# Mixture buffers of their own for the feed-forward keys and receptance, with bank assignment and order of every engine laid anew

**Profile.** The page is one execution under the profiler, slowest core; times in us unless marked ns, Lnnn a source line. Parts: engine busy times, 40 slices in busy tenths (PEclk is TensorE's granted clock), DMA queues, the critical chain, the costliest instruction groups (busy, mean ns, idle before and its releaser), DMA issues.

```text
span 1122.0 us, 15669 instructions
## 1 busy us (share of the span) xinstructions
PE 982.4 (88%) x4160; PEld 614.9 (55%) x4160; DVE 955.9 (85%) x2185; ACT 863.6 (77%) x1585; POOL 903.8 (81%) x862
## 2 busy tenths in 40 slices
PE   2689698999999999999999999999999999879505
PEld 1337274656657474756566574757565564646303
DVE  3854999999999999999999999999999899667561
ACT  3766779889797979798897979797897979464603
POOL 0221999989898989989898989899898989878880
PEclk9889899999999999999999999999999999889756
DMA  6120010111101111111111011111111100111001
GB/s 195 38 57 1 19 38 1 38 39 39 38 20 20 57 20 38 37 38 38 37 38 31 26 19 56 19 38 38 38 39 38 18 22 19 19 38 20 19 0 39
DMA packets 38317, 38.72 MB, mean 35 GB/s; under 512 B 2660, under 2 KB 37864, under 8 KB 38248
## 3 DMA queue, kind: packets, MB, share of 16 engines
q1 hardware_dynamic: 29800, 29.58, 8.3%
q0 software_dynamic: 8448, 8.39, 4.9%
HBM read 29.58 MB, written 8.39 MB: 34 GB/s over the span
## 4 chain that ended last, share of the span: by engine, by line
ACT 25%; POOL 25%; DVE 20%; issue 17%; PE 9%; SPq 1%; DMA 1%; DVEq 0%; POOLq 0%; ACTq 0%
POOL prod L349 18%; DVE psum L1644 7%; ACT n L482 5%; PE psum L893 4%; ACT hidden L617 4%; POOL prod L327 4%; DVE stat L1418 3%; ACT v_dh L586 2%; DVE psum L1585 2%; ACT xr L507 2%; DVE x L1593 2%; ACT rr L544 2%; DVE pp L1516 1%; POOL prob L336 1%; ACT e L540 1%
## 5 line engine op out<-in xcount | busy, mean ns | idle before, releaser
L327 POOL TENSOR_TENSOR prod<-q,kv_ctx 128x256 f32<-128x256 f32 (+5 forms) x448 | 360.0, 847 | 65.5 <-ACT q L482 65.5
L349 POOL TENSOR_TENSOR prod<-prob,v_dh 128x256 f32<-128x256 f32 (+3 forms) x256 | 384.3, 1705 | 17.5 <-ACT prob L592 17.5
L893 PE MATMUL psum<-xk,w_key 128*128 128x512 f32 x512 | 230.6, 604 | 14.0 <-DVE xk L1481 14.0
L1644 DVE TENSOR_REDUCE psum<-prod 128x64 f32<-128x256 f32 (+3 forms) x256 | 192.1, 819 | 50.1 <-POOL prod L349 49.9
L947 PE MATMUL psum<-w_val,hidden 128*128 128x256 f32 x1024 | 226.3, 379 | 0.0
L947 PEld LDWEIGHTS psum<-w_val,hidden 128*128 128x128 f32 x1024 | 193.5, 190 | 32.6 <-issue 7.6
L1615 DVE TENSOR_REDUCE score<-prod 128x16 f32<-128x256 f32 (+5 forms) x448 | 175.7, 467 | 11.7 <-POOL prod L327 11.7
L893 PEld LDWEIGHTS psum<-xk,w_key 128*128 128x128 f32 x512 | 97.6, 193 | 131.1 <-issue 120.4
L442 ACT ACT_TABLE_LOAD x96 | 123.2, 1283 | 2.6 <-PEq L1803 0.9
L907 PE MATMUL psum<-ident,n 128*128 128x128 f32 x384 | 60.0, 290 | 69.4 <-ACT n L482 58.1
L907 PEld LDWEIGHTS psum<-ident,n 128*128 128x128 f32 x384 | 46.9, 148 | 100.1 <-issue 70.0
(11 more groups left out here) (97 smaller groups left out, 1785.7 us busy)
## 6 DMA issues: line engine op xcount, KB each, us to landing
x_in<-in_x SPq DMA_DIRECT2D x16, 512.0 KB, 3.5
kv_ctx<-in_ctx SPq DMA_DIRECT2D x16, 512.0 KB, 4.5
x<-in_x POOLq DMA_DIRECT2D x16, 512.0 KB, 5.8
out<-x SPq DMA_DIRECT2D x16, 512.0 KB, 3.2
w_key<-in_wkey SPq DMA_DIRECT2D x1, 1024.0 KB
w_val<-in_wval SPq DMA_DIRECT2D x1, 1024.0 KB
w_v<-in_v SPq DMA_DIRECT2D x2, 256.0 KB
w_k<-in_wk SPq DMA_DIRECT2D x1, 256.0 KB, 3.6
```

What stands on the lines that cost most here:

```text
L327: ins = pool.tensor_tensor(o, a, b, ALU.mult)
L349: ins = pool.tensor_tensor(o, ph[:, HB * n:HB * n + HB, 0:keys].unsqueeze(2).to_broadcast(shape), vh[:, :, 0:keys].unsqueeze(1).to_broadca ...
L893: mm = pe.matmul(to[:, :], w[:, fi, P * f:P * f + P], src[:, fi, :], start=(fi == 0), stop=(fi == CH - 1))
L1644: ins = dve.tensor_reduce(bank[SUM_BANK][:, row:row + HB * HD], src, AX.X, ALU.add)
```

**Old kernel.**

| | before |
|---|---|
| median of 3 runs | 1121.16 us (1119.32 to 1122.7) |
| profiled execution, its own time | 1123.83 us |
| its span | 1122.0 us |
| PE, busy | 982.4 us (88%) |
| DVE, busy | 955.9 us (85%) |
| POOL, busy | 903.8 us (81%) |
| ACT, busy | 863.6 us (77%) |
| matmuls of the keys (L893, w_key), mean | 604 ns, 512 of them |
| matmuls of the values (L947), mean | 379 ns, 1024 of them |
| ACT table loads | 96, 123.2 us |

**Computes.**

```python
h  = layer_norm(layernorm(x), ln1_w, ln1_b); hh = time_shift(h)
xk, xv, xr = (h * m + hh * (1 - m) for m in (att_tmk, att_tmv, att_tmr))
k, v, sr = xk @ Wk.T, xv @ Wv.T, sigmoid(xr @ Wr.T)
y1 = layernorm(x) + (sr * wkv(time_decay, time_first, k, v)) @ Wo.T
h  = layer_norm(y1, ln2_w, ln2_b); hh = time_shift(h)
xk, xr = h * ffn_tmk + hh * (1 - ffn_tmk), h * ffn_tmr + hh * (1 - ffn_tmr)
x  = x + y1 + sigmoid(xr @ Wrec.T) * (square(relu(xk @ Wkey.T)) @ Wval.T)   # 256 -> 1024 -> 256
x  = x + attention_over_16_heads_of_each_token(layernorm(x), ctx)           # causal over heads, 16 wide
x  = x + (gelu((layernorm(x) @ U1) @ V1 + b1) @ U2) @ V2 + b2               # rank 64
```

**Modification.** Two new buffers, `xk2` and `xr2`, hold the feed-forward mixtures. With them, the banks and the order of the operations within a step are assigned anew on PE, DVE, ACT and POOL, with the waits that follow from it; a few operations move into the step before or after (the transposes of the first norm, some of the attention's key mixture, the third and fourth key projections). The operations themselves, their shapes and their number stay.

```diff
-        xk, xv, xr = (sb(n, [P, CH, W]) for n in ("xk", "xv", "xr"))
+        xk, xv, xr, xk2, xr2 = (sb(n, [P, CH, W]) for n in ("xk", "xv", "xr", "xk2", "xr2"))
...
-        TR1_BANK = [4, 7]
-        K_BANK = [1, 6]
-        V_BANK = [7, 4]
-        R_BANK = [3, 2]
-        O_BANK = [3, 0]
-        TR2_BANK = [7, 6]
+        TR1_BANK = [7, 4]
+        K_BANK = [3, 1]
+        V_BANK = [7, 2]
+        R_BANK = [6, 0]
+        O_BANK = [7, 4]
+        TR2_BANK = [7, 2]
         REC_BANK = [3, 0]
-        KEY_BANK = [1, 6, 4, 3, 7, 0, 4, 6]
-        VAL_BANK = [1, 3]
+        KEY_BANK = [4, 3, 2, 3, 6, 0, 6, 7]
+        VAL_BANK = [2, 1]
         TR4_BANK = [4, 0]
-        U1_BANK, DOWN_BANK = 0, 4
-        LOW_BANK = [0, 6, 1, 1]
-        HIGH_BANK = [1, 7, 0, 0]
-        Y_BANK = [7, 2]
+        U1_BANK, DOWN_BANK = 0, 1
+        LOW_BANK = [4, 0, 4, 4]
+        HIGH_BANK = [3, 1, 3, 3]
+        Y_BANK = [2, 6]
...
-                share_before(xk, f, TR2_BANK[f], 3).then_inc(gk_done, 1)
+                share_before(xk2, f, TR2_BANK[f], 3).then_inc(gk_done, 1)
...
-                share_before(xr, f, TR2_BANK[f], 4).then_inc(gr_done, 1)
+                share_before(xr2, f, TR2_BANK[f], 4).then_inc(gr_done, 1)
...
-                token_major(bank[REC_BANK[s]], s, xr, w_rec, rec_mm)
+                token_major(bank[REC_BANK[s]], s, xr2, w_rec, rec_mm)
...
-                feature_major(bank[KEY_BANK[j]], j, w_key, xk, key_mm)
+                feature_major(bank[KEY_BANK[j]], j, w_key, xk2, key_mm)
...
-                add_now(xk, f, TR2_BANK[f], 3).then_inc(xk2_done, 1)
+                add_now(xk2, f, TR2_BANK[f], 3).then_inc(xk2_done, 1)
...
-                add_now(xr, f, TR2_BANK[f], 4).then_inc(xr2_done, 1)
+                add_now(xr2, f, TR2_BANK[f], 4).then_inc(xr2_done, 1)
```

More of the change, by code:

```diff
@@ L395, in step @@
                     add_aa(i - 2, 1)
+                if on(3):
+                    add_x(i - 3, 1 - p)
                 if on(4):
@@ L626, in step @@
             def step(i, p, on):
-                if on(3):
[L628 to L632, removed]
+                if on(1):
+                    if on(2):
+                        act.wait_ge(r_mm, upto(i - 2, 2))
+                    att_before_r(i - 1, 0)
+                if on(1):
+                    if on(2):
+                        act.wait_ge(v_mm, upto(i - 2, 2))
+                    att_before_v(i - 1, 0)
+                    att_before_v(i - 1, 1)
+                if on(5):
+                    copy_qT(i - 5)
+                if on(1):
+                    att_before_r(i - 1, 1)
+                if on(3):
+                    square(i - 3, 0)
                 if on(3):
@@ L661, in step @@
                     relu(i - 3, 5)
+                    square(i - 3, 3)
+                    square(i - 3, 4)
+                if on(1):
+                    use_table(EXP_SET)
+                    back_ratio(i - 1, 1 - p)
+                if on(4):
+                    use_table(EXP_SET)
+                    probabilities(i - 4, 1)
+                if on(3):
+                    use_table(GELU_SET)
+                    gate_of_rec(i - 3, 0)
                 if on(3):
@@ L726, in step @@
                     use_table(EXP_SET)
-                    both_rstd(i)
+                    both_ln(i)
+                if on(1):
+                    split_rise(i - 1, 0)
+                if on(1):
+                    use_table(EXP_SET)
+                    exp_e1(i - 1, 0)
                 if on(3):
@@ L733, in step @@
                     rstd_of(3, i - 3)
+                if on(0):
+                    use_table(EXP_SET)
+                    both_rstd(i)
+                if on(3):
                     normalise_3(i - 3, 1 - p)
+                if on(1):
+                    use_table(EXP_SET)
+                    exp_e2(i - 1, 0)
+                    below_ceiling(i - 1, 0)
                 if on(4):
@@ L740, in step @@
                     rstd_of(4, i - 4)
+                if on(1):
+                    split_rise(i - 1, 1)
+                if on(1):
+                    use_table(EXP_SET)
+                    exp_bonus(i - 1, 0)
+                if on(1):
+                    use_table(EXP_SET)
+                    exp_e2(i - 1, 1)
+                    below_ceiling(i - 1, 1)
                 if on(4):
@@ L819, in step @@
                     gelu(i - 4, 3)
+                if on(2):
+                    if on(3):
+                        act.wait_ge(rec_mm, upto(i - 3, 2))
+                    ffn_before_r(i - 2, 0)
                 if on(4):
@@ L860, in step @@
                     gelu(i - 4, 7)
[L861 to L869, removed]
                 if on(0):
                     normalise_1(i, p)
+                if on(1):
+                    use_table(GELU_SET)
+                    gate_of_r(i - 1, 1)
                 if on(2):
@@ L877, in step @@
                     relu(i - 2, 0)
-                if on(1):
-                    use_table(GELU_SET)
-                    gate_of_r(i - 1, 1)
+                if on(3):
+                    use_table(EXP_SET)
+                    probabilities(i - 3, 0)
                 if on(2):
-                    square(i - 2, 0)
-            drive(act, step, step, step, lambda: use_table(GELU_SET))
+                    if on(4):
+                        act.wait_ge(down_mm, upto(i - 4, 4, 1))
+                    elif on(3):
+                        act.wait_ge(val_mm, upto(i - 3, 9, 3))
+                    relu(i - 2, 1)
+                if on(0):
+                    if on(1):
+                        act.wait_ge(k_mm, upto(i - 1, 2))
+                    att_before_k(i, 0)
+            drive(act, step, step, step, lambda: use_table(EXP_SET))
         @block.tensor
@@ L1032, in step @@
                     elif on(4):
-                        pe.wait_ge(x2_done, upto(i - 4, 2, 1))
-                    project_val_first(i - 3, 0)
+                        pe.wait_ge(rec_gate, upto(i - 4, 2, 1))
+                    project_key(i - 3, 3)
                 if on(3):
-                    if on(5):
-                        pe.wait_ge(gelu_done, upto(i - 5, 8))
-                    elif on(3):
-                        pe.wait_ge(x1_done, upto(i - 3, 2))
+                    if on(2):
+                        pe.wait_ge(gnum_done, upto(i - 2, 2, 1))
+                    elif on(6):
+                        pe.wait_ge(y_done, upto(i - 6, 2))
+                    elif on(4):
+                        pe.wait_ge(relu_done, upto(i - 4, 8, 7))
+                    project_key(i - 3, 4)
+                if on(3):
+                    if on(2):
+                        pe.wait_ge(gnum_done, upto(i - 2, 2))
+                    elif on(5):
+                        pe.wait_ge(gelu_done, upto(i - 5, 8, 4))
                     elif on(4):
@@ L1044, in step @@
                     if on(3):
+                        pe.wait_ge(relu_done, upto(i - 3, 8, 4))
+                    elif on(5):
+                        pe.wait_ge(gelu_done, upto(i - 5, 8))
+                    elif on(2):
+                        pe.wait_ge(bb_done, upto(i - 2, 2, 1))
+                        pe.wait_ge(aa_done, upto(i - 2, 2, 1))
+                    elif on(4):
+                        pe.wait_ge(rec_gate, upto(i - 4, 2, 1))
+                    project_rec(i - 3, 0)
+                if on(3):
+                    if on(3):
                         pe.wait_ge(relu_done, upto(i - 3, 8, 3))
-                    elif on(5):
-                        pe.wait_ge(qT_done, upto(i - 5, 1))
                     elif on(2):
                         pe.wait_ge(rv_done, upto(i - 2, 2))
+                    elif on(6):
+                        pe.wait_ge(y_done, upto(i - 6, 2, 1))
+                    elif on(4):
+                        pe.wait_ge(x2_done, upto(i - 4, 2, 1))
+                    project_val_first(i - 3, 0)
+                if on(3):
+                    if on(3):
+                        pe.wait_ge(relu_done, upto(i - 3, 8, 6))
+                    elif on(2):
+                        pe.wait_ge(gnum_done, upto(i - 2, 2))
+                    elif on(5):
+                        pe.wait_ge(gelu_done, upto(i - 5, 8, 4))
+                    elif on(4):
+                        pe.wait_ge(rec_gate, upto(i - 4, 2))
+                    project_rec(i - 3, 1)
+                if on(3):
+                    if on(3):
+                        pe.wait_ge(relu_done, upto(i - 3, 8, 5))
+                    elif on(2):
+                        pe.wait_ge(gnum_done, upto(i - 2, 2, 1))
+                    elif on(6):
+                        pe.wait_ge(y_done, upto(i - 6, 2))
                     elif on(4):
@@ L1140, in step @@
                     project_k(i - 1, 1)
+                if on(5):
+                    if on(3):
+                        pe.wait_ge(x2_done, upto(i - 3, 2, 1))
+                    elif on(2):
+                        pe.wait_ge(rv_done, upto(i - 2, 2))
```

(106 more changed lines are left out.)

498 lines of the change are left out of this document (168 added, 330 removed).

**Outcome.** About level: a run takes 0.47% less time than it did.

| | before | after |
|---|---|---|
| median of 7 runs each | 1120.19 us (1119.32 to 1122.7) | 1115.69 us (1114.83 to 1117.23) |
| ratio of after to before | | 0.9953, interval 0.9941 to 0.9965 |
| profiled execution, its own time and span | 1123.83 us, 1122.0 us | 1114.85 us, 1113.0 us |
| PE, DVE, ACT, POOL busy | 982.4, 955.9, 863.6, 903.8 us | 983.2, 956.4, 830.4, 900.0 us |
| ACT table loads | 96, 123.2 us | 70, 89.8 us |

The medians lie 4.5 us apart; the ratio of the runs puts the kernel 0.47% faster; 13 us were forecast. The two profiled executions lie 9.0 us apart: the one of before took longer than all seven of its median, and the one of after is nearly the fastest of its seven.

What follows compares the result with a forecast made beforehand. TensorE and VectorE were taken to share the bound, so only their waits could go: 1.0 us net per group over 12 to 13 full groups, about 13 us, 1121 - 13 = 1108 us, between 1090 and 1130 us.

Steps and rivals of the forecast that it cites:

- TensorE and VectorE share the bound; no order brings a group much under 55 us: Mid-run, both engines busy about 273 of 285.00 us; a group takes 57.3 us, and only their waits can be removed.
- A receptance projection of two matmuls of 618 ns covers the 1.4 us wait: On TensorE, placed between feed-forward transpose and low-rank projection, it should cover most of the 1.4 us wait per group.
- The 0.5 us a step behind the gelu: TensorE's wait at the transposes behind the gelu, 0.5 us per group, should shrink too.
- VectorE's wait for the value products: VectorE's 6.6 us wait over five groups remains while GpSimd stays as busy, giving back part of the gain.
- The table loads: ScalarE's table switches go from six to four a step, saving 2.6 us per group, worth little on an engine with idle time.
- Net 1.0 us per group over 12 to 13 groups, 13 us: Net gain of covered TensorE waits after VectorE gives part back: 1.0 us per full group, about 13 us in all.
- Filling and draining stay as they are: The start and end of the run, outside the full groups, were left unchanged in the forecast.
- A wait for the receptance gate ahead of the first key projection, 1147 us: Strongest slower case: attention's first key projection shares the feed-forward receptance bank, 2 us more per group; slower given 0.27.
- The range, 1090 to 1130 us: Whole kernel: the span given around the predicted 1108 us.

**Why the prediction was wrong.**

The prediction had the sign right and the size wrong: 13 us were forecast, and the kernel went from 1120.19 to 1115.69 us. **The main cause is that the steady part did not gain at all.** A step takes 61.96 us before and 62.06 us after: the wait of 1.42 us of TensorE for the transposed input of the low-rank projection was replaced by one of 1.5 to 1.7 us ahead of the attention's second key projection, which now shares PSUM bank 1 with the values that come right before it. The gain comes from the drain, most of it from one order there.

Point by point:

- *TensorE and VectorE share the bound; no order brings a group much under 55 us.* Wrong in the number. 57.3 us per group came from dividing a window by the value matmuls that it happened to hold, five bursts of them in 285 us. From start to start of one operation a step is 61.96 us. With it TensorE's work is 61.96 less some 2.3 us of waits, 59.6 us, and VectorE's is 296.10 us in 310 us, 59.2 us a step: at most 2.7 us of idle time in each, as the busy shares of 96% said too.
- *A receptance projection of two matmuls of 618 ns covers the 1.4 us wait.* The wait went: the low-rank projection starts without one after the change. The projection is four matmuls, 1.98 us, and so longer than the wait. The 0.5 us a step behind the gelu went too, but 0.6 us behind a copy for the next matmuls took its place. VectorE's wait for the value products stayed, as forecast (5.6 us for 6.6 us in 285 us). The table loads fell from 96 to 70, 33 us less of ScalarE's time, and the steady step did not shorten; what they bring alone was not measured, and a part of one load (0.80 us at 861.87 us) still stands on the chain that ended last after the change.
- *Net 1.0 us per group over 12 to 13 groups, 13 us.* **This is the step that failed.** It took a wait of a busy engine for time on the path. In the kernel before, the chain that ended last has TensorE for 9% only; it runs through ScalarE, GpSimd and VectorE and comes back to the same operation after 61.97 us, a step. With this one swap done alone in the kernel before, the wait vanished, waits of 0.87 and 0.41 us appeared right behind, and the kernel took 1118.29 us against 1119.45 us: 0.14 us a step. The other way round, with the new 1.5 us wait of the kernel after covered by moving the last low-rank projection ahead of it, a step fell by 0.27 us and the kernel took 1113.23 us: a wait of 1.1 us for the next shared bank took its place, and the chain that ended last came back to the same operation after 61.72 us by way of VectorE's residual and 13 us of ScalarE's list.
- *Filling and draining stay as they are.* Wrong for the drain, and it is where the gain was; filling brought 1.07 us in the traces, and the steady steps took it back. The last low-rank projection now stands ahead of the output projection, so in the first step of the drain it fills part of TensorE's wait for GpSimd's quotient. Before, that wait is 3.83 us and the matmuls behind it take 3.75 us instead of 1.89 us per eight; after, it is 2.42 us and they run at full speed. Putting this projection back behind the first half of the output projection, and nothing else, brought the wait (4.43 us) and the half speed back, and the kernel to 1121.87 us against 1119.45 us of before, 6.2 us above the 1115.69 us of the whole change. About 7.8 us of the difference of the traces lie in that step of the drain, and 1.8 us in the steady steps. In the medians, 6.2 us less these 1.8 us leave some 4.4 us for the drain, an estimate. The 9.3 us that the trace of after gains in the drain over that of before exceed the 4.5 us of the medians, and the trace of before is of a long execution. But with the receptance projection moved alone in the kernel before, an execution of 1119.04 us, near the medians, has a first drain step of 63.41 us, much like the 63.64 us of before and not the 56.52 us of after. Where executions of before of median length save the rest stays open. The further 2.16 us that the rest of the drain gained do not hang on this projection: with it put back, that part took 111.53 us against 111.68 us after and 113.84 us before.
- *A wait for the receptance gate ahead of the first key projection, 1147 us.* It did not come about: that projection starts with no wait in the trace of after. The danger was rightly placed in the new sharing of banks, but in the second key projection and not in the first.
- *The range, 1090 to 1130 us,* held the time, but it was centred on a gain that the steady part could not give.

What does the buffers' name in the change bring? Alone, nothing: the kernel before with the two new buffers took 1118.30 us against 1119.45 us, interval 0.9967 to 1.0004. They permit the other order; what counts is the order.

How tightly the orders hold each other is shown by the kernel in which both large waits of TensorE were covered at once. It took 1139.20 us, 1.76% more than before. The key projection, moved behind, delays VectorE's scan, that delays ScalarE's exponentials, and the fourth norm stands behind these in ScalarE's list; TensorE waits 2.12 us for it and then, in about two steps of three, runs at a lower clock. Such steps took 64.2 to 64.4 us, the others 62.5 us, against 62.06 us. Taking 29 us of work from GpSimd in that order changed the step by 0.01 us.

Two pages of the Trainium skill bear on this. "Perfetto Trace Analysis", section Optimization Strategies, advises, when the matmul engine idles, to optimize the engines that are blocking the critical path. This case bears out the words on the critical path: the releaser named at a wait was ScalarE's copy, and covering the wait for it brought 0.14 us a step, since the chain of TensorE's wait was not the one that ended last. "ScalarE: Activation LUTs", section What ACT_TABLE_LOAD costs, gives about 1283 ns for a load and about 1380 ns more for a drain. The load's 1283 ns agree with every group of loads here. The drain does not show in these traces: in the kernel before, for one, a load starts at 877.89 us, 0.02 us after the activation ahead of it ended, and the next activation starts at 879.18 us, 0.01 us after the load's end.

**What to carry to other kernels.**

Before a wait is put into a sum, look whether the chain that ended last goes through it, and what the same engine would wait for next; with three engines at 91 to 96%, a covered wait of 1.4 us returned 0.14 us. When an order and a bank assignment are laid anew, look first for neighbours in the new order that share a bank with a reader between them. Measure a step from start to start of one operation, never by counting instructions in a window, and give the first step of the drain a line of its own: work that is ready, put ahead of a wait there, can save the clock of what follows.

**What the runs showed of the hardware.**

Some waits of TensorE cost more than themselves, since the granted clock fell to the lower of its two levels (1.2 instead of 2.4 GHz) behind them. Behind 3.83 and 4.43 us of waiting for GpSimd, eight matmuls of the output projection took 3.75 us, twice the 1.89 us elsewhere; behind 2.42 us in the kernel after they kept full speed. With the second key projection moved behind the last low-rank projection alone, the wait was 2.64 us, and the sixteen took 5.38 instead of 3.69 us, at a granted clock of 0.70. In the steady part of the kernel with both waits covered, TensorE waits 2.12 us in every step. Behind one of these waits the granted clock averaged 0.63 of full speed over 4.6 us, and four matmuls took 3.43 us; behind the next it was 1.00, and they took 1.88 us. So the length of the wait alone does not tell whether the clock falls. "TensorE: Matmul & The Clock Gate" of the Trainium skill, section What's actually happening, describes a gate between 1.2 and 2.4 GHz set by how busy the array has been; the doubled times agree with those two levels.
